# Second layer: value blocks and two more query blocks in two halves, with the order of the splits moved

## The diff under test

In L2 the blocks v0, v1, q2 and q3 are split too. The steps at which L2's blocks are split are moved: the blocks that were split before are made one or two steps later (o0, for one, in step 2, not 1; q4 in step 2, not 0), the two ctx blocks of L3 one step later, and the low half of L3's value block after the layer norm of F2. Eight products with zeros stand ahead of the very first weight block.

```diff
-FIRST_ZEROS, MORE_ZEROS = 8, 2
+FIRST_ZEROS, MORE_ZEROS, ZEROS_AHEAD = 8, 2, 8
-PLAIN_QUERIES = 4
+PLAIN_QUERIES = {"L1": 4, "L2": 2, "L3": 4}
...
-    return block[1] == "base" and block[0] != "F3" or block[0] in ("L0", "L1") or block[:2] == ("L2", "v")
+    return block[1] == "base" and block[0] != "F3" or block[0] in ("L0", "L1")
...
-            ("L1", 8): named("L2", "k0"), ("L1", 9): named("L2", "k1"),
-            ("L2", 8): named("L3", "kctx"), ("L2", 9): named("L3", "vctx"), ("L3", 8): named("L3", "o7"), ("L3", 9): [("F3", "base")]}
-for lay_ in ("L2", "L3"):
+            ("L1", 8): named("L2", "k0"), ("L1", 9): named("L2", "k1"), ("L1", 11): named("L2", "v0"),
+            ("L2", 9): named("L3", "kctx"), ("L2", 10): named("L3", "vctx"), ("L3", 8): named("L3", "o7"), ("L3", 9): [("F3", "base")]}
+for lay_ in ("L3",):
     for i_, names_ in enumerate((("q4", "o0"), ("q5",), ("o1",), ("q6",), ("q7",), ("o4",), ("o5",), ("o6",))):
         SPLIT_AT[lay_, i_] = named(lay_, *names_)
-SPLIT_AT["L2", 0], SPLIT_AT["L2", 1], SPLIT_AT["L2", 2] = named("L2", "q4"), named("L2", "o0"), named("L2", "q5", "o1")
+for i_, names_ in enumerate((("q2",), ("v1", "q3"), ("q4", "o0"), ("q5", "o1"), ("q6",), ("q7",), ("o4",), ("o5",), ("o6",))):
+    SPLIT_AT["L2", i_] = named("L2", *names_)
...
-                        if i in (GROUPS + 1, GROUPS + 2):
-                            high_half(at("L3", "v", "ctx") if lay == "L2" else at("F3", "base"), i - GROUPS - 1)
+                        if lay == "L2" and i == GROUPS + 1:
+                            high_w(at("L3", "k", "ctx"))
+                        if lay == "L2" and i > GROUPS + 1:
+                            high_half(at("L3", "v", "ctx"), i - GROUPS - 2)
+                        if lay == "L3" and i in (GROUPS + 1, GROUPS + 2):
+                            high_half(at("F3", "base"), i - GROUPS - 1)
...
             take_rows(("L2", "k", 1))
+            low_w(at("L2", "v", 0))
             attend("L2")
             add_sum("L2")
             layer_norm(5)
+            low_w(at("L3", "v", "ctx"))
             take_rows(("L3", "k", "ctx"))
...
-                stream_raw(sum_bank[:, :], at("L2", "v", j), lambda c: cT32[:, c, :], True, True).then_inc(values_full, 1)
+                stream(sum_bank[:, :], at("L2", "v", j), ctx_rows, True, True).then_inc(values_full, 1)
...
             q_bank, k_bank = bank_free(("L0", "q")), bank_free(("L0", "k"))
+            for _ in range(ZEROS_AHEAD):
+                nc.tensor.matmul(k_bank, xT[0][:, 0, :], xT[0].rearrange("p c r -> p (c r)"), start=True, stop=True)
             stream_raw(q_bank, at("L0", "q"), lambda c: xT32[:, c, :], True, False, ready=plain_of(0))
```

More of the change, by code:

```diff
@@ L99, in native @@
     if block[1] == "q":
-        return block[0] == "L0" or block[2] < PLAIN_QUERIES
+        return block[0] == "L0" or block[2] < PLAIN_QUERIES[block[0]]
     if block[1] == "o":
         return block[2] not in SPLIT_OUTPUTS[block[0]]
-    return block[1] == "base" and block[0] != "F3" or block[0] in ("L0", "L1") or block[:2] == ("L2", "v")
+    return block[1] == "base" and block[0] != "F3" or block[0] in ("L0", "L1")
 SPLITTED = [b_ for b_ in STREAM if not native(b_)]
@@ L127, in high_slots @@
     for m_, block_ in enumerate(SPLITTED):
-        late_ = block_ in (("L2", "k", 0), ("L2", "k", 1)) or block_[0] == "L1"
+        late_ = block_ in (("L2", "k", 0), ("L2", "k", 1), ("L2", "v", 0)) or block_[0] == "L1"
         free_ = [k_ for k_ in range(HIGH_L1 if late_ else HIGH)]
@@ L1065, in attend @@
                             for n in split_in(lay, i - 1):
-                                if STREAM[n] != ("F3", "base"):
+                                if STREAM[n] not in (("F3", "base"), ("L3", "v", "ctx")):
                                     low_w(n)
@@ L1102, in attend @@
                         for n in split_in(lay, i):
-                            low_w(n)
+                            if STREAM[n] != ("L2", "v", 0):
+                                low_w(n)
                     if lay == "L1" and i in (4, 5):
@@ L1490, in attend @@
                         inside = {2 if wide else 0: attention_parts} if i >= LAG_S else {}
-                        if i < PLAIN_QUERIES:
+                        if i < PLAIN_QUERIES[lay]:
                             dense_x((lay, "q", i), phase, inside)
                         else:
-                            dense((lay, "q", i), x_rows, phase if i == PLAIN_QUERIES and not wide else None, inside)
+                            dense((lay, "q", i), x_rows, phase if i == PLAIN_QUERIES[lay] and not wide else None, inside)
                     if wide and i == 0:
```

## The computation

```python
q = rmsnorm((x_ln @ Wq.T) in 32 heads of 128, q_norm_w)
k = rmsnorm((ctx @ Wk.T) in 8 heads, k_norm_w)
v = (ctx @ Wv.T) in 8 heads
probs = softmax(q @ k.T / sqrt(128) + mask)
x = x + (probs @ v) @ Wo.T
```

## The kernel as it stood

| | |
|---|---|
| time, median of 3 runs | 307.56 us |
| the profiled execution | 306.05 us, span 304.3 us (slowest core) |
| TensorE busy | 293.0 us (96%) |
| VectorE busy | 208.4 us (69%) |
| ScalarE busy | 138.3 us (45%) |
| `w_low` on VectorE | 28 instructions, 63.9 us |
| granted TensorE clock | 0.999 to 1.000 on every core |

### Its profile

The page is one execution under the profiler, slowest core; times in us unless marked ns, Lnnn a source line. Parts: engine busy times, 40 slices in busy tenths (PEclk is TensorE's granted clock), DMA queues, the critical chain, the costliest instruction groups (busy, mean ns, idle before and its releaser), DMA issues.

```text
span 304.3 us, 3972 instructions; the slowest of 8 cores (303.1 to 304.3 us)
## 1 busy us (share of the span) xinstructions
PE 293.0 (96%) x1391; PEld 182.6 (60%) x1391; DVE 208.4 (69%) x339; ACT 138.3 (45%) x262; POOL 12.1 (4%) x17
## 2 busy tenths in 40 slices
PE   8799999999999999999989999999999899999996
PEld 6344544566655445654557666666564678677885
DVE  4227324899986754457888886966249998775884
ACT  3521231364323442465746667522356635547540
POOL 1000100001111001000000000000000000000022
PEclk9999999999999999999999999999999999999999
DMA  6999999999999999999975896106999957000001
GB/s 180 278 334 302 359 322 330 333 309 354 332 324 341 328 275 284 293 283 279 255 249 187 272 255 202 60 0 184 323 266 306 295 176 251 6 0 1 2 0 34
DMA packets 11823, 69.73 MB, mean 229 GB/s; under 512 B 1446, under 2 KB 2470, under 8 KB 3996
## 3 DMA queue, kind: packets, MB, share of 16 engines
q1 hardware_dynamic: 11648, 69.34, 72.4%
q10 hardware_dynamic: 156, 0.14, 0.2%
HBM read 69.22 MB, written 0.26 MB: 228 GB/s over the span
## 4 chain that ended last, share of the span: by engine, by line
PE 67%; DVE 16%; issue 8%; ACT 4%; DMA 4%; SPq 1%; DVEq 0%; ACTq 0%
PE bank L1224 30%; PE bank L1149 6%; PE bank L1155 6%; PE bank L1162 5%; DVE w_low L758 5%; PE o_banks L1470 4%; PE bank L1307 4%; DMA w_ring<-in_w 4%; PE bank L1178 2%; PE bank L1455 2%; DVE small L1024 2%; PE bank L1480 2%; PE bank L1445 1%; ACT w_high L450 1%; DVE small L1036 1%
## 5 line engine op out<-in xcount | busy, mean ns | idle before, releaser
L758 DVE TENSOR_TENSOR w_low<-w_ring,w_high 128x2048 fp32r<-128x2048 f32 x28 | 63.9, 2288 | 8.8 <-ACT w_high L450 8.5
L450 ACT ACTIVATE w_high<-w_ring 128x1024 fp32r<-128x1024 f32 x56 | 55.6, 1048 | 0.0
L1224 PE MATMUL bank<-w_ring,oT 128*128 128x512 f32 x112 | 52.1, 599 | 1.7 <-DMA w_ring<-in_w 1.6
L1224 PE MATMUL bank<-w_ring,l_rows 128*128 128x512 f32 x112 | 51.7, 599 | 0.7 <-ACT l_rows L500 0.7
L1224 PEld LDWEIGHTS bank<-w_ring,l_rows 128*128 128x128 f32 x112 | 20.0, 190 | 21.1 <-issue 20.8
L1224 PEld LDWEIGHTS bank<-w_ring,oT 128*128 128x128 f32 x112 | 19.8, 190 | 21.0 <-issue 19.8
L504 ACT ACTIVATE qT<-bank 128x512 f32<-128x512 f32 x25 | 14.8, 593 | 33.5 <-PE bank L1307 33.4
L550 ACT ACTIVATE s_sb<-s_sb 128x256 f32<-128x256 f32 (+1 forms) x24 | 11.7, 489 | 32.4 <-DVE s_sb L1025 32.3
L1307 PEld LDWEIGHTS bank<-identity,rows 128*128 128x128 f32 x128 | 15.6, 140 | 11.6 <-issue 6.9
L1224 PE MATMUL bank<-w_ring,cT 128*128 128x512 f32 x48 | 22.4, 593 | 0.0
L1470 PE MATMUL o_banks<-pT,v 64*128 64x256 f32 (+1 forms) x96 | 19.6, 413 | 0.7 <-ACT pT L561 0.5
(11 more groups left out here) (184 smaller groups left out, 412.7 us busy)
## 6 DMA issues: line engine op xcount, KB each, us to landing
w_ring<-in_w SPq DMA_DIRECT2D x61, 1024.0 KB, 9.6
w_ring<-in_w SPq DMA_DIRECT2D x2, 512.0 KB, 6.9
packed<-in_packed SPq DMA_DIRECT2D x1, 512.0 KB, 26.3
bias_F<-in_biasF SPq DMA_DIRECT2D x2, 256.0 KB, 16.0
up_F<-in_upF SPq DMA_DIRECT2D x2, 256.0 KB, 7.9
gate_w<-in_gF SPq DMA_DIRECT2D x1, 504.0 KB, 20.1
up_F<-in_upF SPq DMA_DIRECT2D x1, 448.0 KB, 24.0
x<-in_x SPq DMA_DIRECT2D x1, 256.0 KB, 2.9
```

The lines of the kernel that those rows point to most:

```text
L450: nc.scalar.activation(high_area(n)[:, half], ring[n % RING][:, half], ACT.Copy).then_inc(w_hi, 1)
L758: nc.vector.tensor_tensor(low_area(n), ring[n % RING][:, :], high_area(n).bitcast(F32), ALU.subtract).then_inc(w_lo, 1)
L1224: ins = nc.tensor.matmul(dst, lhs(c), w[:, c, :], start=first and c == 0, stop=last and c == KC - 1)
```

## A guess before measuring

TensorE and VectorE were both taken as close to their limit in L2, with VectorE pacing the steps from step 4 on. 307.5 + 3.5 + 3.2 + 0.5 + 1.0 = 315.7 us, stated as 315.3 us, range 311 to 318.5.

## On the chip

The edit cost 3.5% of the run time.

| | before | after |
|---|---|---|
| time, median | 307.48 us | 317.55 us |
| ratio, with its 95% interval | | 1.0354 [1.0297, 1.0411] |
| span of the profiled execution, slowest core | 304.3 us | 315.9 us (cores 312.7 to 315.9) |
| TensorE busy | 293.0 us | 297.3 us |
| VectorE busy | 208.4 us | 217.2 us |

A forecast was written before the change was run, and what follows sets the result against it.

The forecast's parts named there:

- The saving on TensorE: In L2, four blocks split instead of native: each about 0.7 us cheaper on TensorE, about 2.8 us in all.
- The early steps: Steps 0 to 3 of L2: three more subtractions (6.8 us), about half absorbed by idle time, make `low_o` 3.5 us later.
- The tail: End of L2: o5's subtraction now stands behind the last probabilities, so o5 waits 3.2 us for its low half.
- The further wait at o6: End of L2, after o5: o6 waits for `low_o` and its own subtraction, about 0.5 us.
- vctx: VectorE's subtraction of vctx moves between the layer norm and the rows of kctx, about 1 us more.
- The products ahead of the first block: Kernel start: the eight products with zeros fall into a wait for the weights of L0 k and should cost nothing.

## Review

### Why the prediction was right, and which steps missed

The main cause: in the third attention layer VectorE's list already decided the time as much as TensorE's, and the change gave it three more subtractions of 2.29 us ahead of the first low half that TensorE needs (four in all, with eight more copies on ScalarE) and set part of its list later. In the changed kernel the low half of output 0 came 3.5 us later than before, and the low products of output block 5 waited 3.08 us. TensorE's blocks became cheaper, and it lost the saving, and 10 us more, in waits and behind them, partly at half its clock. Time 317.55 us for 307.48 us; 315.3 us had been forecast, within 311 to 318.5 us.

In what follows q, v and o with a number are a query, value and output block of that layer, kctx and vctx the key and value block of the next one; the low half of a block is what VectorE's subtraction leaves (`w_low`), that of an output is `oT_lo`. Step 4 is the first in which TensorE does an output block, the tail what follows its last query block.

- **The saving on TensorE: 2.8 us forecast and left out of the sum; about 2.4 us, and it did not show.** The forecast had 0.7 us a block, from the recorded length of a native block (3.60 us) and the distance between two starts of a split one. From start to start a native value block took 3.44 us and a split one 2.85 us, so nearer 0.6 us. With the subtractions of the tail and of vctx set earlier again and the clock held, the kernel still took 308.9 us of span against 304.3 us.

- **The early steps: 3.5 us forecast, 3.5 us measured, and the clock besides.** It was said that three more subtractions before output block 0, half of them absorbed by idle time, delay the low half of output 0 by 3.5 us. That half came at 161.54 us instead of 158.03 us. That half of them would be absorbed had not been worked out from the trace, so the exact hit is in part luck. With two of the four blocks (v1 and q3) native again, cores 0 to 3 were 2.4 us faster although TensorE had about 1.2 us more to do; with all four native and q6 split a step later, the query block of step 4 started at 159.42 us, 0.4 us sooner than before the change (159.81 us). One thing was left out: ScalarE's list is fuller as well, and its copy of output 0 ended the longest wait there, 1.96 us. Moving that copy ahead of the copies of o1 let output block 0 start 1.9 us sooner and left the spans as they were (308.0 to 308.8 us on cores 0 to 3, 307.8 to 308.9 us without it), as VectorE's half was still due. So the longest wait in the timeline stood next to the one that counted. Whether ScalarE's four copies fewer have a part in the 2.4 us was not tried by itself; in the changed kernel ScalarE waited 2.30 and 2.55 us for VectorE in steps 2 and 3, and VectorE for ScalarE only 0.60 us at a time. The Trainium skill, in "VectorE: DVE Perf Modes", section "The TRN2 errata — SBUF-src ops pay a fixed extra latency per instruction", gives (N + 151)/0.96 ns for a float32 `tensor_tensor` add, 2291 ns at N = 2048; the subtractions of this trace agree, 2288 ns mean over 32 of them.

- **The tail: 3.2 us forecast, 3.08 us measured.** It was said that the low half of o5 now comes behind the last probabilities. It does (197.85 us behind 197.51 us), and TensorE idles 3.08 us. With that subtraction put ahead of the last probabilities, and those of o6 and kctx one step earlier, the kernel took 313.71 us (1.0214 of the kernel before, against 1.0354), with a new wait of 1.13 us for the last probabilities in it. With the four blocks native but the late order and the products at the start kept it took 311.79 us, 1.5% more than before: that much the later places cost without the four blocks, the half clock behind the wait included.

- **The further wait at o6: 0.5 us forecast, and mis-sized.** On the slowest core there was none, as the products before it ran at half the clock and ended late; with the clock held it was 0.87 us.

- **vctx: 1.0 us forecast, 0.86 us measured**, as a wait for the rows of kctx at 218.46 us; gone when the subtraction went back ahead of the last sum of the layer.

- **The step that failed by omission: the clock.** The sum took the waits of TensorE at their length and had no term for what the products behind them cost, and that is why the forecast came out 2.2 us low (0.4 us of it was taken off the sum of 315.7 us without a reason). After the waits of step 4 and of o5 the granted clock was 0.50, that is 1.2 GHz, and groups of four products took 1.91 us instead of 1.1 us. With products whose results nobody reads put in the waits, and the real work released as late as before, the clock stayed at 1.00 and the kernel took 315.01 us: 2.5 us were the clock's. That run also tests the sum, which had come to 315.7 us without the clock. The Trainium skill, "TensorE: Matmul & The Clock Gate", section "What's actually happening", says that "the default state is throttled, and activity releases the throttle", with 1.2 and 2.4 GHz as the states; the trace agrees on both levels (granted clock 0.50 and 1.00), and the run with the filled waits, at 0.999 to 1.000 on every core, agrees that activity holds the upper one; no run here shows that the lower one is the default.

- **The products ahead of the first block: nothing forecast, nothing seen.** They ran from 7.62 to 9.57 us in the changed kernel, the weights of L0 k were still waited for (1.02 us, where it had been 1.60 us), and that block started at 14.64 us instead of 14.45 us. They were not taken out by themselves; that 0.2 us is all that the traces leave for them.

The parts add up on the slowest core: the query block of step 4 is 5.1 us late (3.5 and 1.6 of clock), o7 10.8 us (0.4 won back on the way, 3.1 of wait, about 3.0 of clock and of what follows o5), the value block vctx 11.75 us, and the span 11.6 us.

### What to carry to other kernels

Moving work from the engine that looks busiest to one that it waits for can make the kernel slower even where the busy shares say that there is room: VectorE was at 69% of the span but at 79% (12.87 of 16.30 us) in the steps that the subtractions went into, and at 84% (11.79 of 14.00 us) behind them. Ask for each added instruction what stands behind it in that engine's own list, and who waits for that; here three subtractions set earlier in the list, with no work removed, gave back about 4 of 10 us. And price a new wait of TensorE of 2 to 3 us at more than its length, as the products behind it may run at half the clock: here that cost 2.5 us on top.

### What was not expected of the hardware

The clock fell in step 4 although no single wait there was longer than 1.96 us: on the slowest core it fell in the last of three waits of 1.47, 0.58 and 1.96 us with short transposes between them (granted clock 0.97 from 157.70 to 158.70 us, 0.50 behind that). How long it stayed low differed between cores that execute the same program: mean clocks of 0.978 to 0.995, and spans of 315.9 and 312.7 us at the two ends. On core 3 the clock stayed up through the wait at o5 (3.07 us), and its low products took 0.73 us instead of 1.22 us:

```profile
198.52 0.73 PE L1157 MATMUL bank<-w_low,oT_hi 128*128 128x512 f32 x2 [3.07 <-DVE w_low L763]
```

The metric is the slowest of eight cores, so it takes the worst of them. With the waits filled the cores lay within 1.2 us.
